# A graph network on one Trainium2 core: row normalisations in five groups of tiles, with the squares on ScalarE

### Which function is being tuned?

```python
def norm(x):                                     # over a row's 256 values
    m = x.mean(-1, keepdims=True)
    return (x - m) / sqrt(x.var(-1, keepdims=True) + 1e-5)

x = x + segment_sum(edge_weight * (norm(x) @ W)[dst], src) + bias      # norm0: 50000 edges, W is L0_gnn_weight
h = norm(x)                                                            # norm1
x = x + experts4(h, gates = top2(layernorm(gat(h @ W_gat, edges32k)))) # 4 experts, gelu
h = norm(x)                                                            # norm2
for layer in 3:                                                        # l0, l1, l2: 50000 edges, 4 heads of 64
    h = gat(h @ W, a_src, a_dst, edges) + b                            # with activation or residual
x = x + h
h = norm(x)                                                            # norm3
y = x + norm(h + experts2(h)) * gamma + beta                           # norm4; y is stored
```

### What does the change do?

The normalisation is rewritten in five groups of five tiles (`GN = 5`). DVE sums the rows of all five groups and makes negative means; ACT squares each tile with the negative mean as bias and lets the same instruction sum the squares (`accum_out`), then takes the root of a group's five values with the division by 256 and the epsilon in the same instruction; DVE takes the reciprocal of a group's five values and writes each of its tiles with one instruction, `(src - mean) * (1/std)`. `done` now counts groups. `project` loads its weights at once, and PE waits before each tile for that tile's group. norm1 stands in one stage with `gate`, norm2 with `l0p`, and norm4 with `finish`; norm3 keeps its stage. `finish` multiplies and adds by groups, and SP stores a group when it is made.

```diff
-def norm_rows(nc, block, m, name, src, dst, square=None, done=None):
+def norm_rows(nc, block, m, name, src, dst, done=None):
...
     @block.vector
     def _(dve):
         chain = Chain(dve, steps)
-        chain.next(nc.vector.tensor_reduce(mean, src, AX.X, ALU.add))
-        chain.next(nc.vector.tensor_scalar(mean, mean, 1.0 / D, None, ALU.mult))
-        chain.next(nc.vector.tensor_tensor(dst, src, wide(mean), ALU.subtract))
-        chain.next(nc.vector.tensor_tensor(square, dst, dst, ALU.mult))
-        chain.next(nc.vector.tensor_reduce(var, square, AX.X, ALU.add))
-        nc.vector.tensor_scalar(var, var, 1.0 / D, LN_EPS, ALU.mult, ALU.add).then_inc(var_ready, 1)
-        dve.wait_ge(std_ready, 1)
-        chain.next(nc.vector.reciprocal(std, std))
-        chain.next(nc.vector.tensor_tensor(dst, dst, wide(std), ALU.mult))
-        if done is not None:
-            dve.sem_inc(done, 1)
+        for g in range(groups):
+            at = slice(g * GN, (g + 1) * GN)
+            chain.next(nc.vector.tensor_reduce(mean[:, at], src[:, at, :], AX.X, ALU.add))
+            nc.vector.tensor_scalar(mean[:, at], mean[:, at], -1.0 / D, None, ALU.mult).then_inc(summed, 1)
+        dve.wait_ge(summed, groups)
+        for g in range(groups):
+            at = slice(g * GN, (g + 1) * GN)
+            dve.wait_ge(squared, g + 1)
+            chain.next(nc.vector.reciprocal(std[:, at], std[:, at]))
+            for t in range(g * GN, (g + 1) * GN):
+                ins = nc.vector.tensor_scalar(dst[:, t, :], src[:, t, :], mean[:, t:t + 1], std[:, t:t + 1], ALU.add, ALU.mult)
+            if done is not None:
+                ins.then_inc(done, 1)
...
     @block.scalar
     def _(act):
-        act.wait_ge(var_ready, 1)
-        nc.scalar.activation(std, var, ACT.Sqrt).then_inc(std_ready, 1)
+        filled = m.sem(f"{name}_filled")
+        for g in range(groups):
+            at = slice(g * GN, (g + 1) * GN)
+            act.wait_ge(summed, g + 1)
+            for t in range(g * GN, (g + 1) * GN):
+                ins = nc.scalar.activation(m.squares[:, t % GN, :], src[:, t, :], ACT.Square, bias=mean[:, t:t + 1], accum_out=var[:, t:t + 1])
+            ins.then_inc(filled, 1)
+            act.wait_ge(filled, g + 1)
+            nc.scalar.activation(std[:, at], var[:, at], ACT.Sqrt, scale=1.0 / D, bias=m.eps[:, 0:1]).then_inc(squared, 1)
...
     @block.sync
     def _(sp):
-        if after is not None:
-            sp.wait_ge(after, 1)
         sp.dma_start(wt[:, :, 0:width], w_in.rearrange("(k p) n -> p k n", p=P)).then_inc(loaded, 16)
...
         def turn(t):
             if t >= TB:
                 pe.wait_ge(copied, t - TB + 1)
+            if after is not None:
+                pe.wait_ge(after, t // GN + 1)
...
-        if after is not None:
-            pe.wait_ge(after, 1)
         turn(0)
...
-        sp.wait_ge(made, 1)
-        sp.dma_start(y_out[0:(NT - 1) * P, :].rearrange("(t p) d -> p t d", p=P), m.xn[:, 0:NT - 1, :]).then_inc(stored, 16)
+        n_stored = 0
+        for g in range(groups):
+            sp.wait_ge(made, g + 1)
+            first, last = g * GN, min((g + 1) * GN, NT - 1)
+            sp.dma_start(y_out[first * P:last * P, :].rearrange("(t p) d -> p t d", p=P), m.xn[:, first:last, :]).then_inc(stored, 16)
+            n_stored += 16
...
+        dve.wait_ge(normed, groups)
         dve.wait_ge(loaded, 32)
         chain.next(nc.vector.tensor_tensor(m.x[:, :, :], m.x[:, :, :], m.prod[:, 0, :].unsqueeze(1).to_broadcast([P, NT, D]), ALU.add))
-        chain.next(nc.vector.tensor_tensor(m.xn[:, :, :], m.xn[:, :, :], m.bias[:, :].unsqueeze(1).to_broadcast([P, NT, D]), ALU.mult))
-        nc.vector.tensor_tensor(m.xn[:, :, :], m.xn[:, :, :], m.x[:, :, :], ALU.add).then_inc(made, 1)
+        for g in range(groups):
+            at = slice(g * GN, (g + 1) * GN)
+            nc.vector.tensor_tensor(m.xn[:, at, :], m.xn[:, at, :], m.bias[:, :].unsqueeze(1).to_broadcast([P, GN, D]), ALU.mult).then_inc(scaled, 1)
+            dve.wait_ge(scaled, g + 1)
+            nc.vector.tensor_tensor(m.xn[:, at, :], m.xn[:, at, :], m.x[:, at, :], ALU.add).then_inc(made, 1)
...
-            norm_rows(nc, block, m, "norm1", m.x[:, :, :], xn, square=hidden)
-
-        with Stage(nc, m) as block:
-            project(nc, block, m, "gate", a["L0_ffn_W_gat"], 16, m.xn, table_gate, a["L0_ffn_att_src"], a["L0_ffn_att_dst"], ends_gate, keep_t=m.xt)
+            normed = m.sem("norm1_done")
+            norm_rows(nc, block, m, "norm1", m.x[:, :, :], xn, done=normed)
+            project(nc, block, m, "gate", a["L0_ffn_W_gat"], 16, m.xn, table_gate, a["L0_ffn_att_src"], a["L0_ffn_att_dst"], ends_gate, keep_t=m.xt,
+                    after=normed)
```

### What does the profiler show before the change?

How to read it: one execution, slowest core, us unless ns; L and a number is a source line. 1 busy time by engine, 2 the same in 40 slices (tenths; PEclk the granted TensorE clock), 3 DMA queues, 4 the chain that set the end, 5 groups by cost and what they waited for, 6 DMA issues and landing times. The chain is left out here.

```text
span 4616.0 us, 86590 instructions
## 1 busy us (share of the span) xinstructions
PE 2996.3 (65%) x23551; PEld 1853.8 (40%) x23551; DVE 2952.3 (64%) x8769; ACT 1879.7 (41%) x6577; POOL 2507.5 (54%) x2504
## 2 busy tenths in 40 slices
PE   3587856676375557996666664666664666663393
PEld 2351113333143335774344443444442444442272
DVE  6769989889736653225566665566666466667425
ACT  0000000000047762111677774577774577775210
POOL 3777747777237760000677771677772577773100
PEclk7769989999655558998555556655555655555596
DMA  2100013333211100000534442534442544442000
GB/s 85 32 2 2 2 55 105 106 106 106 44 12 9 9 8 21 21 0 27 128 105 106 105 104 47 126 105 105 105 103 50 123 105 104 105 104 47 21 0 30
DMA packets 201215, 297.98 MB, mean 65 GB/s; under 512 B 110659, under 2 KB 140318, under 8 KB 201022
## 3 DMA queue, kind: packets, MB, share of 16 engines
q0 software_dynamic: 108656, 245.98, 21.8%
q1 hardware_dynamic: 92398, 50.07, 4.3%
HBM read 272.84 MB, written 23.05 MB: 64 GB/s over the span
## 5 line engine op out<-in xcount | busy, mean ns | idle before, releaser
L759 POOL DMA_INDIRECT work<-table_att,work x1368 | 1354.5, 990 | 1131.8 <-ACT work L857 716.0
L928 PE MATMUL psum<-ident,work 128*128 128x128 f32 x1656 | 558.8, 475 | 438.9 <-ACT work L881 437.9
L778 DVE TENSOR_TENSOR work<-work 128x512 f32<-128x512 f32 x414 | 288.1, 696 | 610.3 <-issue 292.7
L936 PE MATMUL psum<-work 128*32 128x65 f32 (+1 forms) x13248 | 418.2, 294 | 314.0 <-ACT work L888 279.0
L928 PEld LDWEIGHTS psum<-ident,work 128*128 128x128 f32 x1656 | 302.3, 183 | 738.8 <-ACT work L881 573.0
L881 ACT ACTIVATE work<-work 128x128 f32<-128x128 f32 x1656 | 529.6, 391 | 134.6 <-DVE work L798 133.9
L871 ACT ACTIVATE work<-psum,work 128x128 f32<-128x128 f32 x1656 | 473.8, 370 | 231.9 <-DVE work L807 225.2
L436 POOL DMA_INDIRECT sorted<-xt x400 | 435.8, 1089 | 187.2 <-issue 121.6
L936 PEld LDWEIGHTS psum<-work 128*32 128x32 f32 x13248 | 331.2, 164 | 433.7 <-issue 313.8
L503 ACT ACTIVATE stats<-stats 128x25 f32<-128x25 f32 x5 | 1.1, 223 | 1223.9 <-DVE stats L493 1223.9
L793 DVE SCALAR_TENSOR_TENSOR acc<-acc,work,psum 128x65 f32 (+1 forms) x1656 | 446.2, 269 | 77.3 <-DMA acc<-table_att 13.2
(11 more groups left out here) (302 smaller groups left out, 4344.9 us busy)
## 6 DMA issues: line engine op xcount, KB each, us to landing
work<-table_att,work POOLq DMA_INDIRECT x1368
table_att<-acc SPq DMA_DIRECT2D x75, 132.0 KB
acc<-table_att SPq DMA_DIRECT2D x12, 812.5 KB
work<-table_sum,index POOLq DMA_INDIRECT x415, 2.8
sorted<-xt POOLq DMA_INDIRECT x400, 2.2
sorted<-work SPq DMA_DIRECT2D x8, 622.5 KB, 8.8
work<-sorted SPq DMA_DIRECT2D x8, 622.5 KB, 7.6
work<-table_gate,work POOLq DMA_INDIRECT x288, 2.4
```

What stands on the lines that cost most here:

```text
L759: nc.gpsimd.indirect_dma_start(out=rows[s][:, t, :], out_offset=None, in_=table[:, 0:rw], in_offset=bass.IndirectOffsetOnAxis(ap=f.index[s ...
L778: nc.vector.tensor_tensor(f.z[s % 2], rows[s][:, :, hw:rw].unsqueeze(3).to_broadcast([P, QD, HEADS, DB]), f.pen[s % 2][:, :, :].unsqueeze( ...
L928: nc.tensor.transpose(ps_p[s % 2][:, t * P:(t + 1) * P], f.pt[s % 2][:, t, :], m.ident[:, :]).then_inc(turned2, 1)
L936: ins = nc.tensor.matmul(ps_s[s % 2][DB * h:DB * (h + 1), t, :], f.p[s % 2][:, t, DB * h:DB * (h + 1)], rows[s][:, t, h * w1:(h + 1) * w1] ...
```

### How fast was the old version?

| what | value |
|---|---|
| time, median of 3 runs | 4619.43 us (4615.87 to 4620.11) |
| the profiled execution's own time | 4617.73 us |
| its span | 4616.0 us |
| busy: PE, PEld, DVE, ACT, POOL | 65%, 40%, 64%, 41%, 54% of the span |

### Faster or slower?

Faster: a run takes 2.3% less time than it did.

The changed kernel takes **4511.3 us** (median of 4 runs, 4504.91 to 4515.58), beside 4619.77 for the kernel before in the same comparison (4 runs, 4615.87 to 4620.25): a ratio of 0.9766 with a 95% interval from 0.9749 to 0.9783. The forecast was 4511. The profiled execution took 4508.29 us, with a span of 4506.6.

The account below looks back on a forecast made before the run. It took DVE alone to bound the five normalisations, 34.8 of 35.3 us each. Gains of 22.5 + 20.8 + 21.1 + 16.0 + 19.0 + 9.0 = 108.4 us gave 4511 us beside 4619.4, range 4496 to 4538.

Parts of the forecast that it names:

- six terms: Gains: norm0 and `sup` 22.5, norm1 and `gate` 20.8, norm2 and `l0p` 21.1, norm3 16.0, norm4 and `finish` 19.0, stores 9.0 us.
- The norm: New normalisation, from 35.3 us: 19.3 us for norm0, norm2, norm3 and norm4, 18.5 for norm1.
- The rival of dear sums: ACT's squares: summing at its high price, 0.28 us each, norms of 23.8 us (22.5 for norm1), total 4533; chance 0.14.
- Who sets the end: In four norms ACT, done at 17.3 us, then DVE's last group, 19.3; in norm1 DVE's 18.5 us.
- The drain at a load: At four norms' table loads: 1.38 us of idle ACT ahead of the first root, total 4516 us; chance 0.04.
- `sup`: norm0 and `sup`, first sum to last copy: 68.5 us falls to 45.9, first product at about 17.6, gain 22.5 us.
- the 28.3 us from the first product to the last copy: In `sup`: the time at PE's pace in the kernel before, added unchanged to 17.6 us to give 45.9.
- `gate` and `l0p`: norm1 and norm2 to the end of their folds: 19.8 and 22.55 us, gains 20.8 and 21.1; projections keep their length.
- The stores: Behind the last addition: four of five stores overlap, the last takes 5 us instead of 13.99, gain 9.0 us.
- the 13.99 us: At the kernel's end: time of the old 3.2 MB output, whose own rate was used to price the last store.
- POOL beside norm0: Beside norm0: POOL's scatter moves earlier; DVE sets that stage's end, about 23 us before POOL would be next.
- The slower rival: TensorE's clock stays at 0.50 in `sup`, `l0p` and the permute: 124 us lost against 108, 4635 us; chance 0.03.

Follow-up runs that it names:

- e5: Changed kernel with a one-column root at the head of ACT's part of every normalisation: 4524.6 us, 0.9762 of the kernel before.
- e9: Changed kernel with 16 unread transposes of the identity ahead of the first product of `sup`, `gate` and `l0p`: 4495.79 us, 0.9701 of the kernel before.
- e6: Changed kernel with the folds of `gate` and `l0p` moved on DVE between the norm's sums and writes: 4517.15 us, 0.9752 of the kernel before.
- e12: Changed kernel with the five groups of `finish` taken from last to first, the 53-row store issued first: 4524.01 us, 0.9762 of the kernel before.
- e2: Kernel before with joined stages, early loads, tile-by-tile projection start and five stores, but its wide norm kept: 4607.43 us, 0.996 of the kernel before.
- e13: Changed kernel with the edits of e5, e6, e9 and e12 together: 4486.15 us, 0.9681 of the kernel before.

### Why was the prediction right?

The forecast named 4511 and 4511.3 was measured; the sum of the gains was 108.4 and the places show 107.5. The mechanism is right and no large errors cancel: four of the six terms are within 1.0 us, and the two that were mis-sized are known. That the hit is within 0.3 us is luck all the same: the runs spread from 4504.9 to 4515.6, the errors of the six terms, 5.1 us in size, cancel to 0.9, and the untouched stretches gave 2 us. (Rows 1 hold four of the five norms, and not three; nothing hangs on it.)

- **The norm.** Predicted 19.3 us for four and 18.5 for norm1, measured 19.0 to 19.4 and 17.7. The price that no row showed, the sum in ACT's square, was taken as 0.10 (a small instruction overlapped), and is a read of 0.186 that adds about 0.09; squares 0.49 apart against 0.505. The single-tile writes cost 1.70 to 1.71 for five behind norm0 (taken: 1.77) and 1.74 to 1.88 in norm0, beside POOL's transfers. The row of two scalars on 128 elements was the right neighbour. The rival of dear sums is out by these rows.
- **Who sets the end.** ACT, at four places by the table load in mid-group, as e5 shows; at norm1 DVE is nearly even with it. The drain at a load, a rival in the prediction, is in no place: the root starts 0.01 us behind the load, and moving the load is worth the load alone (e5). The Trainium skill ("ScalarE: Activation LUTs", What ACT_TABLE_LOAD costs) gives that drain as about 1.38 us. The trace does not agree.
- **`sup`**: right in its mechanism (first product at 17.54, predicted 17.6), 1.6 us too large in size (0.8 in the second profile). The step that failed is the 28.3 us from the first product to the last copy, taken unchanged from before, where the first tile was slow and the second a little (1.91 and 1.22 us); in the changed kernel three tiles, and in its second profile two, ran at the low clock there (30.0 and 29.2 us), and e9 gives those back.
- **`gate` and `l0p`**: the folds come directly behind the writes, as predicted, 1.0 and 0.5 us more than the sum had, mostly from the cheaper norm. That they kept DVE's fold ahead of the first product was named, and e6 shows its price: 9 us.
- **The stores**: 9.0 predicted, 7.6 measured. The failed step is the use of the 13.99 us as one rate: it is 9 us at 349 GB/s and a slow end of 53 KB on about one engine, which five stores do not shorten and an earlier place takes out of the end (e12). Two pieces of those 13.99 us in the kernel before (share of the DMA engines and GB/s last):

```profile
4610.00:4612.00 2.00, 0.00 (x0) 0.00 (x0) 0.00 (x0) 0.00 (x0) 0.00 (x0) 0.50 1.03 348
...
4614.00:4616.00 2.00, 0.00 (x0) 0.00 (x0) 0.00 (x0) 0.00 (x0) 0.00 (x0) 0.50 0.04 15
```

- **POOL beside norm0**: the prediction had its transfers "as if held by the wide DVE instructions". They were, but only by three of them: before, the transfers that ran under L490, L491 and L496 took 7.47, 6.56 and 6.71 us, and ended 0.8 us behind the DVE instruction; under the wide sums (L488, L492) they took 0.95 to 1.16. e2, with the wide norm, has the same three, and the changed kernel has none in norm0.
- **The slower rival**, a clock that is not granted, did not come: `l0p` has 0.96 as before. But its evidence, `gate` at 0.50 for 60 us, was taken as given where it could be changed: the largest gain left in this part of the kernel, 24.6 us, lay in it, and the prediction passed it by.

### What carries over to other kernels?

Where a wide instruction of one engine fills a stretch alone, cut it into groups and let a second engine do one step of each: here a third of what the norms gained was the fewer and cheaper steps and two thirds that the two engines work side by side. Once they are even, a moved table load or fold of a few us is seen where the stretch ends, unless the engine behind it gives it back (`l0p` in e5). Read the granted clock of every stretch that TensorE fills: one that stays low while its row is full may need no less work, only a few transposes in the idle time before it, as `gate` did. At the end of a kernel, look at the transfer rate of the last microseconds and not at their mean: a small odd-sized store belongs ahead of the large ones.

### What did the runs show of the hardware?

- An activation that sums its results is followed by its own instruction, `ACTIVATION_READ_ACCUMULATOR`, 0.186 us long, of which 0.09 is seen when the next activation follows at once.
- Squares and roots alternate five times in a norm with one table load: the other four roots, and every square behind them, need none (norm1 has none at all). Norm0 has a second load, ahead of ACT's first square and under DVE's first sum; with a root first (e5) that one serves the squares too.
- The same 25 tiles of `gate` ran at 0.50 for 60.21 us after an idle TensorE, and at 0.98 for 35.65 after 3.67 us of transposes of 128 columns; what in `gate`'s own work fails to raise the clock, while it holds it, stays open. The same 16 transposes ahead of `sup` gave a first tile of 1.03 us in two runs and of 1.79 in a third (e13).
- POOL's indirect transfers took 6.56 to 7.47 us under DVE's wide TENSOR_TENSOR instructions (128x6400), and 0.95 to 1.16 under its wide sums of the same length.
- A store of 53 rows moved 12 to 24 GB/s at a share of about one DMA engine of 16, one of 512 KB ahead of it 349.
